# Layer 0's rows with messages, re-cut between VectorE, ScalarE, TensorE and GpSimd in a four-layer graph network

## The chip, the cores and the metric

The kernel runs on one core of one Trainium2 chip. The metric is the time of one execution on the device in microseconds. Before the change three runs gave 3677.08, 3684.54 and 3686.88 us; the median is 3684.54.

## The reference

Four graph layers with residual and layer norm on 20,000 nodes of 256 features and 5,000 edges sorted by destination. The change concerns layer 0, an attention layer (TransformerConv):

```python
q = (x @ Wq + bq).reshape(N, H, C)           # N = 20000, H = 4, C = 64
k = (x @ Wk + bk).reshape(N, H, C)
v = (x @ Wv + bv).reshape(N, H, C)
alpha = jnp.einsum('ehc,ehc->eh', q[dst], k[src]) * scale
a = softmax of alpha over the edges of each destination
msg = a[:, :, None] * v[src]
agg = jax.ops.segment_sum(msg, dst, num_segments=N)
out = agg.reshape(N, D) + (x @ Wskip + bskip)
out = jax.nn.gelu(out, approximate=False)
out = (out - mu) * jax.lax.rsqrt(var + LN_EPS) * gamma + beta_ln
# and around it, for every layer:
x = _layernorm(x + layer(x))
```

So a node that gets messages needs: attention-weighed values, their sum per destination, plus the skip product and its bias, gelu, a first layer norm with gamma and beta, the residual x, and a second layer norm.

## The kernel before

`dense` computes 10,000 nodes that have no part in any message through all four layers. `layers01` and `layers23` compute the other 10,000 slots, one slot per edge end, in rows of 500 (`C`), a row being four tiles (`J`) of 125 partitions (`R`) by 256 features (`D`). A row is a buffer of 125 x 1024 float32.

In `layers01` every engine runs its own in-order program over turns k. A table gives the turn of each piece of work: `score_turns` (layer 0 in turns 0 to 9) and `row_turns`. Rows 0 to 9 are layer 0's rows without messages (turns 2 to 11), rows 10 to 19 layer 0's rows with messages (turns 12 to 21), then layer 1's rows without messages (20 to 29) and with messages (30 to 39, turns 38 to 47). `row_in` turns a turn number into a row; `msg(r)` and `layer(r)` say what a row is. The work of one row is spread over several turns. For a layer 0 row with messages, whose turn is T:

- turn T-2: GpSimd gathers the row's own node features into `own` by four indirect DMAs (`fetch`, L1251), one per tile, after a copy of the indices (L1248); VectorE weighs the values, `ms = V * attn` (`weigh`, L1501), 125 x 1024 elements with the attention broadcast over 64 channels of each of four heads
- turn T-1: TensorE transposes `own` and then `ms` into PSUM (`turned`, L1297); ScalarE copies the transposed own row to `owT` (L1427); VectorE sums the messages per destination with a scan (`sums`, L1513), keeps the carry (L1516) and masks all but the last of a destination (L1518), into `msT`
- turn T: TensorE computes `Wskip` times the own row and adds the transposed-back sums with an identity (L1406, L1410); VectorE adds beta to `own` (`with_beta`, L1490), adds `bskip` to the product out of PSUM into `y` (L1650) and, after a drain, tells ScalarE
- turn T+1: ScalarE computes gelu from `y` into the single buffer `v` (L1435); VectorE takes the first norm's statistics of `v` (`ln_stats`, L88 and L92), GpSimd makes the reciprocal deviation (`ln_pool`, L127 and L129), VectorE subtracts the mean and applies gamma (L109), multiplies by the reciprocal deviation and adds residual plus beta (L114), and takes the second norm's statistics (L88, L92)
- turn T+2: GpSimd makes the second norm's reciprocal deviation and the bias (L127, L129, L1260, L1262), ScalarE applies it (L1476) and issues the store (L1078, L1079)

Within a turn k the order of the queues before the change is: VectorE: `weigh` of the row of turn k+2, `sums` of k+1, first norm's statistics of k-1, beta of k, L109 and L114 of k-1, L1650 of k, second norm's statistics of k-1. GpSimd: second norm of k-2, own gathers of k+2, first norm (`ln_pool`) of k-1. TensorE: transposes of k+1, product of k. ScalarE: gelu of k-1, copies of k+1, second norm of k-2 and its store. PSUM is a ring of six banks (`RING`); in these turns the two own transposes, the two message transposes and the two halves of the product take one each. `emptied` and `by_act` count which engine empties which bank.

In layer 1's rows with messages the product is a bias row, brought in by a matmul of a single row of ones (`one`, L1409), plus the identity term (L1410).

## Time and profile before

| | |
|---|---|
| median of three runs | 3684.54 us |
| the profiled execution | 3694.56 us, of which the span of instructions is 3692.7 us |
| busy: PE, PEld, DVE | 2904.5, 1987.9, 2076.9 us |
| busy: ACT, POOL | 949.4, 1990.5 us |
| instructions | 37793 |

The span starts at the first instruction; all times in the trace count from there. Engines are written PE (TensorE matmul), PEld (its weight loads), DVE (VectorE), ACT (ScalarE) and POOL (GpSimd). The stage of layer 0's rows with messages is two slices of the forty in the page, so shares of the whole span say little about it; it has to be read by stretches and by the timeline of one turn.

### The profile page before, as it was taken

The numbers are of one execution on the slowest core, as the hardware profiler recorded it, in microseconds if no ns is written. First come the engines' busy times: TensorE is split into PE (matmuls) and PEld (weight loads), VectorE is DVE, ScalarE is ACT, GpSimd is POOL, SyncE is SP. The second block draws the span as 40 slices with busy tenths as digits, with TensorE's granted clock in tenths as the row PEclk, the third lists the DMA queues.
The fourth block names the chain that finished last, engine by engine and source line by source line (L and its number), as shares of the span: only waits on it lengthen the run. The fifth ranks groups of instructions, "written<-read, shape, count | busy, mean of one in ns | idle before, by whom it ended". The sixth has DMA issues, their size and how long they took to land. (4 is left out here: it accounts for less than half of the span.)

```text
span 3692.7 us, 37793 instructions
## 1 busy us (share of the span) xinstructions
PE 2904.5 (79%) x11677; PEld 1987.9 (54%) x11677; DVE 2076.9 (56%) x4865; ACT 949.4 (26%) x1625; POOL 1990.5 (54%) x2034
## 2 busy tenths in 40 slices
PE   5685999999999948856285857897997899999421
PEld 4463565555555536646284636786663556666211
DVE  8975666666666214588626953654462441255365
ACT  0051222222222212322231112232332332222221
POOL 1505677777776357645681248743666641033586
PEclk9896999999999978868675558998998999999755
DMA  4000010010110023222440237664656765244443
GB/s 136 2 2 23 18 22 21 21 21 23 23 23 12 17 72 81 72 56 68 119 113 27 69 111 211 179 180 127 169 136 191 200 187 138 67 115 126 116 125 88
DMA packets 303166, 323.60 MB, mean 88 GB/s; under 512 B 99697, under 2 KB 254360, under 8 KB 302378
## 3 DMA queue, kind: packets, MB, share of 16 engines
q0 software_dynamic: 117120, 115.20, 12.8%
q1 hardware_dynamic: 111832, 124.56, 12.5%
q10 hardware_dynamic: 74060, 81.94, 7.5%
q8 instruction: 77, 1.26, 0.1%
q14 instruction: 77, 0.63, 0.1%
HBM read 197.20 MB, written 123.30 MB: 87 GB/s over the span
## 5 line engine op out<-in xcount | busy, mean ns | idle before, releaser
L55 PE MATMUL l_ring<-l_owT,k_W 128*128 128x500 f32 x640 | 276.6, 591 | 11.1 <-DVE l_owT L2188 11.1
L308 PE MATMUL dense_ring<-dense_g,k_W 128*128 128x500 f32 x640 | 271.5, 582 | 0.0
L2174 DVE TENSOR_TENSOR_SCAN l_agg<-l_seg,l_carry,l_ring 128x500 f32<-128x500 bf16 x140 | 167.0, 1240 | 147.3 <-PE l_ring L2015 138.2
L2015 PE MATMUL l_ring<-k_ident,l_ms 125*128 125x125 f32 x560 | 87.4, 310 | 192.2 <-DVE l_ms L2161 189.2
L1936 POOL DMA_INDIRECT l_ow<-X,l_io x160 | 202.4, 1265 | 51.2 <-issue 35.4
L55 PEld LDWEIGHTS l_ring<-l_owT,k_W 128*128 128x128 f32 x640 | 122.0, 193 | 152.3 <-issue 139.8
L374 ACT ACTIVATE dense_g<-dense_ring,k_b 128x500 f32<-128x500 f32 x160 | 108.2, 676 | 343.9 <-PE dense_ring L308 343.8
L308 PEld LDWEIGHTS dense_ring<-dense_g,k_W 128*128 128x128 f32 x640 | 121.6, 190 | 139.0 <-issue 138.0
L2098 ACT ACTIVATE l_owT<-l_ring 128x500 f32<-128x500 f32 x180 | 94.7, 585 | 385.5 <-PE l_ring L2003 381.3
L2015 PEld LDWEIGHTS l_ring<-k_ident,l_ms 125*128 125x128 f32 x560 | 74.5, 162 | 211.6 <-DVE l_ms L2161 198.8
L2003 PE MATMUL l_ring<-k_ident,l_ow 125*128 125x125 f32 x880 | 121.3, 288 | 77.0 <-DMA l_ow<-X,l_io 73.5
L2035 PE MATMUL l_ring<-k_Wself,l_owT 128*125 128x256 f32 x640 | 167.7, 403 | 8.9 <-ACT l_owT L2098 6.4
L127 POOL TENSOR_SCALAR l_n_vare<-l_n_mv 125x4 f32<-125x4 f32 x40 | 14.9, 373 | 277.9 <-issue 242.5
L2003 PEld LDWEIGHTS l_ring<-k_ident,l_ow 125*128 125x128 f32 x880 | 106.7, 150 | 95.8 <-DMA l_ow<-X,l_io 76.8
L308 PE MATMUL dense_ring<-dense_h,k_Wself 128*128 128x500 f32 x320 | 150.4, 594 | 0.4 <-ACT dense_h L374 0.4
L308 PE MATMUL dense_ring<-dense_x3T,k_W 128*128 128x500 f32 x320 | 148.2, 587 | 0.0
L65 PE MATMUL dense_pA<-k_W,dense_g 128*125 128x256 f32 x640 | 143.4, 382 | 1.5 <-ACT dense_g L374 1.5
L2052 PE MATMUL l_ring<-k_W,l_owT 128*125 128x512 f32 x320 | 144.2, 604 | 0.0
L2161 DVE TENSOR_TENSOR l_ms<-l_ms,k_norm 125x1024 f32<-125x1024 f32 (+1 forms) x30 | 47.4, 1584 | 170.6 <-DMA l_ms<-G,l_ix 73.1
L2035 PEld LDWEIGHTS l_ring<-k_Wself,l_owT 128*125 128x125 f32 x640 | 125.8, 202 | 30.4 <-ACT l_owT L2098 11.2
L2080 PE MATMUL l_ring<-k_W,l_hT 128*125 128x256 f32 x640 | 141.2, 379 | 0.0
L1476 ACT ACTIVATE l_y<-l_y,l_nm,l_nB_rstd 125x256 f32<-125x256 f32 x160 | 82.9, 589 | 218.2 <-POOL l_nm L1262 218.2
(444 smaller groups left out, 7319.3 us busy)
## 6 DMA issues: line engine op xcount, KB each, us to landing
X<-l_y ACTq DMA_DIRECT2D x40, 448.0 KB
H<-l_y ACTq DMA_DIRECT2D x40, 448.0 KB
l_ow<-H SPq DMA_DIRECT2D x40, 448.0 KB
G<-l_y ACTq DMA_DIRECT2D x20, 896.0 KB
l_ow<-G SPq DMA_DIRECT2D x20, 896.0 KB
l_own<-X SPq DMA_DIRECT2D x20, 448.0 KB
X2s<-l_ow SPq DMA_DIRECT2D x20, 448.0 KB
l_res<-X2s SPq DMA_DIRECT2D x20, 448.0 KB
```

The lines of the kernel that those rows point to most:

```text
L55: mm = e.matmul(out, w[:, k, m * P:(m + 1) * P], xT[:, k, :], start=first and k == 0, stop=last and k == blocks - 1)
L65: mm = e.matmul(out[0:R, j, :], xT[:, k, j * R:(j + 1) * R], w[:, k, :], start=k == 0, stop=k == blocks - 1)
L308: mm = e.matmul(ring[:, slot[n], 0:C], wt[:, k, m * P:(m + 1) * P], xin[:, k, :], start=k == 0, stop=k == nb - 1)
L374: e.activation(out[:, m, :], ring[:, slot[n], 0:C], f, bias=bias[:, m:m + 1]).then_inc(s_ev, 1)
L1936: e.indirect_dma_start(buf[:, j, :], None, tab, bass.IndirectOffsetOnAxis(ap=ib[:, j:j + 1], axis=0)).then_inc(s_row, 16)
L2003: mm = e.transpose(bank((n, "o", b))[:, j * R:(j + 1) * R], src[:, j, b * P:(b + 1) * P], K["ident"][0:R, 0:R])
L2015: mm = e.transpose(bank((n, "m", b))[:, j * R:(j + 1) * R], rows(ms[q % 3], n)[:, j, b * P:(b + 1) * P], K["ident"][0:R, 0:R])
L2035: mm = e.matmul(tiles((k, "M", j // 2))[:, j % 2, :], x[:, b, j * R:(j + 1) * R], w[:, b, :], start=a == 0 and b == 0, stop=a == len(terms ...
L2052: mm = e.matmul(bank((k, "M", j))[0:R, :], xT[:, b, j * R:(j + 1) * R], K["W1"][:, b, :], start=b == 0, stop=b == DB - 1)
L2080: mm = e.matmul(tiles((n, "c", j // 2))[:, j % 2, :], hT[n % 2][:, b, j * R:(j + 1) * R], w[:, b, :], start=b == 0, stop=b == nb - 1)
L2098: e.activation(owT[n % 2][:, b, :], bank((n, "o", b))[:, 0:C], ACT.Copy).then_inc(s_ea, 1)
L2174: e.tensor_tensor_scan(a[:, b, :], sg[:, c * C:(c + 1) * C], bank((n, "m", b))[:, 0:C], carry[:, b:b + 1], ALU.mult, ALU.add).then_inc(s_e ...
```

## The change

It calls the rows of layer 0 with messages `early` and gives them another path:

- weighing moves from VectorE to ScalarE: sixteen activations of 64 columns (four tiles by four heads), each with its attention column as a per-partition scale; they wait for `s_attn`, given at the end of the first softmax
- the bias `bskip` is added by TensorE: one matmul of one row of ones by 256 columns per tile opens the sum, then the two skip matmuls of 256 columns, then the two identity terms. Layer 1's bias is also one matmul of 256 columns instead of two of 128
- gelu reads the product from PSUM, in two halves of 512 columns, into `v`; VectorE's addition of `bskip` and its signal are gone, and ScalarE empties these banks
- VectorE starts a turn with `head`: statistics of the first norm and L109's subtraction and gamma; then `sums`; then `tail`: beta, the multiplication by the reciprocal deviation, the residual; then the second norm's statistics
- GpSimd computes the first norm's reciprocal deviation before the gathers, not after them

```diff
+    def early(r):
+        return msg(r) and layer(r) == 0
...
     def by_act(use):
+        if use[1] == "R":
+            return early(use[0])
...
+                rp = row_in.get(k - 1)
+                if rp is not None and early(rp):
+                    ln_pool(e, K, LA[rp % 2], rp // 2 + 1)
                 r = row_in.get(k + 2)
                 if r is not None and layer(r) == 0:
...
-                rp = row_in.get(k - 1)
-                if rp is not None:
+                if rp is not None and not early(rp):
                     ln_pool(e, K, LA[rp % 2], rp // 2 + 1)
...
+                        if msg(r):
+                            e.matmul(out, one[0:1, :], K["bias1" if layer(r) else "bskip"][0:1, :], start=True, stop=False)
+                            for b in range(DB if layer(r) == 0 else 0):
+                                e.matmul(out, owT[r % 2][:, b, cols], K["Wskip"][:, b, :], start=False, stop=False)
                         for m in range(DB if msg(r) else 0):
-                            here = slice(m * P, (m + 1) * P)
-                            if layer(r) == 0:
-                                for b in range(DB):
-                                    e.matmul(out[:, here], owT[r % 2][:, b, cols], K["Wskip"][:, b, here],
-                                             start=b == 0, stop=False)
-                            else:
-                                e.matmul(out[:, here], one[0:1, :], K["bias1"][0:1, here], start=True, stop=False)
-                            mm = e.matmul(out[:, here], aT[:, m, cols], K["ident"][:, :], start=False, stop=True)
+                            mm = e.matmul(out[:, m * P:(m + 1) * P], aT[:, m, cols], K["ident"][:, :], start=False,
+                                          stop=m == DB - 1)
...
+                if rp is not None and early(rp):
+                    if early(rp - 1):
+                        e.wait_ge(s_vf, rp - half)
+                    else:
+                        e.wait_ge(s_free, rp)
+                    for b in range(2):
+                        e.wait_ge(s_R, summed[rp] - 1 + b)
+                        e.activation(v[:, 2 * b:2 * b + 2, :], tiles((rp, "R", b)), ACT.Gelu).then_inc(s_ea_, 1)
...
+                r = row_in.get(k + 2)
+                if r is not None and early(r):
+                    q, n = row_use(r), r % half
+                    e.wait_ge(s_attn, 1)
+                    e.wait_ge(s_Tm, q - 2)
+                    for j in range(J):
+                        for h in range(4):
+                            here, c = slice(h * 64, (h + 1) * 64), n * J + j
+                            a = e.activation(ms[q % 3][:, j, here], V[:, c, here], ACT.Copy, scale=attn[:, h, c:c + 1])
+                    a.then_inc(s_w, 1)
...
+            def head(r):
+                L, t = LA[r % 2], r // 2 + 1
+                empty(e, (r, "R", 1))
+                ln_stats(e, L, t, v)
+                y_free(e, r)
+                wait(e, L["s_var"], t)
+                for j in range(J):
+                    ins = e.scalar_tensor_tensor(out=y[r % YS][:, j, :], in0=v[:, j, :], scalar=L["mv"][:, j, 0:1],
+                                                 in1=K["gamma0"][:, :], op0=ALU.subtract, op1=ALU.mult)
+                ins.then_inc(s_vf, 1)
+
+            def tail(r):
+                L, t = LA[r % 2], r // 2 + 1
+                own_there(e, r)
+                e.wait_ge(s_To, r + 1)
+                with_beta(r)
+                e.drain()
+                e.wait_ge(L["s_rstd"], t)
+                for j in range(J):
+                    ins = e.scalar_tensor_tensor(out=y[r % YS][:, j, :], in0=y[r % YS][:, j, :],
+                                                 scalar=L["rstd"][:, j:j + 1], in1=own[r % OWN][:, j, :], op0=ALU.mult,
+                                                 op1=ALU.add)
+                ins.then_inc(s_free, 1)
...
             for k in range(-1, END + 2):
+                rp = row_in.get(k - 1)
+                if rp is not None and early(rp):
+                    head(rp)
                 r = row_in.get(k + 2)
-                if r is not None and msg(r):
+                if r is not None and msg(r) and layer(r) == 1:
                     weigh(r)
...
                 r = row_in.get(k)
-                if r is not None:
+                if r is not None and not early(r):
                     own_there(e, r)
...
-                if rp is not None:
+                if rp is not None and early(rp):
+                    tail(rp)
+                elif rp is not None:
                     src = v if layer(rp) == 0 else y[rp % YS]
...
-                if r is not None and (layer(r) == 0 or msg(r)):
+                if r is not None and (layer(r) == 0 or msg(r)) and not early(r):
                     y_free(e, r)
```

## Rows read from the trace of the kernel before

**Rows 1.** Sums by stretch: each engine's busy us, granted PE clock, DMA share, GB/s.

```profile
1643.60:1647.20 3.60, 3.56 (x17) 3.56 (x18) 3.31 (x9) 1.68 (x3) 0.00 (x0) 0.50 0.00 0
1647.20:1652.60 5.40, 5.34 (x49) 5.15 (x47) 5.14 (x10) 2.40 (x5) 4.05 (x7) 1.00 0.00 0
...
1661.50:1741.40 79.90, 46.70 (x322) 45.75 (x321) 69.60 (x160) 20.43 (x36) 46.03 (x55) 0.78 0.25 66
...
2030.00:2180.00 150.00, 114.56 (x342) 81.11 (x342) 136.19 (x330) 22.82 (x44) 41.48 (x66) 0.50 0.22 62
```

**Rows 2.** Timeline of one turn on VectorE: start, us, operation, idle before and releaser.

```profile
1629.52 1.41 DVE L88 BATCH_NORM_STATS2 l_nB_stats<-l_y 125x6 f32<-125x256 f32 x4 [0.18 <-issue]
...
1631.33 1.19 DVE L1501 TENSOR_TENSOR l_ms<-l_V,l_attn 125x1024 f32<-125x1024 f32 x1
1632.61 2.40 DVE L1513 TENSOR_TENSOR_SCAN l_msT<-l_seg,l_carry,l_ring 128x500 f32<-128x500 bf16 x2
...
1636.47 1.40 DVE L88 BATCH_NORM_STATS2 l_nA_stats<-l_v 125x6 f32<-125x256 f32 x4
...
1642.57 1.68 DVE L114 SCALAR_TENSOR_TENSOR l_y<-l_y,l_nA_rstd,l_own 125x256 f32<-125x256 f32 x4 [1.25 <-POOL l_nA_rstd L129]
1644.16 1.28 DVE L1650 TENSOR_TENSOR l_y<-l_ring,k_bskip 125x512 f32<-125x512 f32 x2
1645.62 1.41 DVE L88 BATCH_NORM_STATS2 l_nB_stats<-l_y 125x6 f32<-125x256 f32 x4 [0.18 <-issue]
```

**Rows 3.** Timeline of GpSimd: the same turn, turn 21, and layer 1's first gather.

```profile
1631.57 1.03 POOL L127 TENSOR_SCALAR l_nB_vare<-l_nB_mv 125x4 f32<-125x4 f32 x1 [5.14 <-DVE l_nB_mv L92]
...
1634.79 1.35 POOL L1251 DMA_INDIRECT l_own<-in_x_dram,l_io  x1 [0.32 <-POOL l_io L1248]
...
1639.47 1.35 POOL L1251 DMA_INDIRECT l_own<-in_x_dram,l_io  x1 [0.30 <-issue]
1640.89 0.51 POOL L127 TENSOR_SCALAR l_nA_vare<-l_nA_mv 125x4 f32<-125x4 f32 x1
...
1757.04 0.23 POOL L127 TENSOR_SCALAR l_nB_vare<-l_nB_mv 125x4 f32<-125x4 f32 x1 [5.47 <-DVE l_nB_mv L92]
...
1790.84 0.37 POOL L1248 COPY l_im<-k_m1s 125x4 uint32<-125x4 uint32 x1
```

**Rows 4.** Timeline of VectorE in turn 23, where these steps follow one another.

```profile
1778.87 1.23 DVE L1490 TENSOR_TENSOR l_own<-l_own,k_beta 125x1024 f32<-125x1024 f32 x1
1780.01 1.67 DVE L109 SCALAR_TENSOR_TENSOR l_y<-l_y,l_nA_mv,k_gamma 125x256 f32<-125x256 f32 x4
1781.75 1.67 DVE L114 SCALAR_TENSOR_TENSOR l_y<-l_y,l_nA_rstd,l_own 125x256 f32<-125x256 f32 x4
1783.51 1.41 DVE L88 BATCH_NORM_STATS2 l_nB_stats<-l_y 125x6 f32<-125x256 f32 x4
```

**Rows 5.** Timeline of TensorE: this stage, a skip product, and layer 1's weight loads.

```profile
1424.92 3.62 PE L1400 MATMUL l_ring<-k_Wskip,l_owT 128*125 128x256 f32 x16
...
1643.64 1.93 PE L1297 MATMUL l_ring<-k_ident,l_own 125*128 125x125 f32 x8 [5.82 <-DMA l_own<-in_x_dram,l_io]
...
1647.58 0.38 PE L1410 MATMUL l_ring<-k_ident,l_msT 128*125 128x128 f32 x2
1647.80 0.60 PE L1406 MATMUL l_ring<-k_Wskip,l_owT 128*125 128x128 f32 x4
...
2060.49 0.49 PEld L1409 LDWEIGHTS l_ring<-k_bias,l_one 1*125 1x125 f32 x2 [0.23 <-issue]
```

**Rows 6.** ScalarE: groups by line (busy, mean ns) and timeline of pointer-scaled activations.

```profile
L2115 ACT ACTIVATE l_ow<-l_ow,k_self 125x512 f32<-125x512 f32 x40 | 25.6, 710 | 7.7 <-ACT l_y L2144 5.4 <-issue 2.2
L2115 ACT ACTIVATE l_t<-l_ow,k_self 125x256 f32<-125x256 f32 x40 | 17.1, 496 | 27.1 <-DMA l_ow<-X,l_io 16.5 <-issue 4.8 <-PE l_ring L2003 2.0
...
1634.37 2.07 ACT L1476 ACTIVATE l_y<-l_y,l_nm,l_nB_rstd 125x256 f32<-125x256 f32 x4 [2.94 <-POOL l_nm L1262]
...
2871.22 1.70 ACT L2115 ACTIVATE l_t<-l_ow,k_self 125x256 f32<-125x256 f32 x4 [10.77 <-DMA l_ow<-X,l_io]
```

More of the change, by code:

```diff
@@ L1191, in layers01 @@
             "s_w", "s_ag", "s_R", "s_u", "s_g", "s_free", "s_nrm"))
+        s_vf, s_attn = sem("s_vf"), sem("s_attn")
         s_sv, s_sp, s_sub, s_exp, s_zero = (sem(n) for n in ("s_sv", "s_sp", "s_sub", "s_exp", "s_zero"))
@@ L1430, in _ @@
                 rp = row_in.get(k - 1)
-                if rp is not None and layer(rp) == 0:
+                if rp is not None and early(rp):
[6 more added lines that the diff above has]
+                        e.activation(v[:, 2 * b:2 * b + 2, :], tiles((rp, "R", b)), ACT.Gelu).then_inc(s_ea_, 1)
+                if rp is not None and layer(rp) == 0 and not msg(rp):
                     e.wait_ge(s_u, rp + 1)
@@ L1490, in with_beta @@
                 e.tensor_tensor(own[r % OWN][:], own[r % OWN][:], wide(K[f"beta{layer(r)}"][:, :]), ALU.add)
+            def head(r):
[20 more added lines that the diff above has]
+                ins.then_inc(s_free, 1)
             def weigh(r):
-                q, n, l = row_use(r), r % half, layer(r)
-                h = 4 * (l + 1)
+                q, n, h = row_use(r), r % half, 8
                 e.wait_ge(s_Tm, q - 2)
-                if l:
-                    e.wait_ge(s_ea_, emptied[2 * half - 1, "v", 1][1])
+                e.wait_ge(s_ea_, emptied[2 * half - 1, "v", 1][1])
                 rows = [t[:, :, :].rearrange("p j (h c) -> p j h c", h=h)
@@ L1582, in softmax @@
                 e.tensor_copy(attn[:, 0:h, :], adP[0:R, 0:g * HT].rearrange("p (h t) -> p h t", h=h))
-                e.drain()
+                e.drain().then_inc(s_attn, 1)
             e.memset(crow[:], 0.0)
@@ L1608, in _ @@
                     sums(r)
-                rp = row_in.get(k - 1)
-                if rp is not None:
+                if rp is not None and not early(rp):
                     if layer(rp) == 0:
@@ L1639, in _ @@
                         with_beta(r)
-                if rp is not None:
+                if rp is not None and early(rp):
+                    tail(rp)
+                elif rp is not None:
                     src = v if layer(rp) == 0 else y[rp % YS]
```

## The prediction, made before the changed kernel was run

> **What bounds the kernel now.** I read the page first, then the sums by stretch, then the timeline of one turn, engine by engine. The change touches layer 0's rows with messages, turns 12 to 21 of `layers01`, which lie between about 1588 and 1766 us. In the five whole turns from 1661.5 to 1741.4 us VectorE is busy 69.6 of 79.9 us, TensorE 46.7, GpSimd 46.0, ScalarE 20.4 [rows 1]: a turn is 15.98 us and VectorE has 13.9 us of work in it. Its one real idle stretch is the wait of L114 for the reciprocal deviation that GpSimd computes (1.25 us) [rows 2]. GpSimd is late there because `ln_pool` stands behind four row gathers (1634.79 to 1640.82) [rows 3]. TensorE waits for those same gathers (5.82 us before the transposes at 1643.64) but has time: its products end before VectorE comes to them. So VectorE in order of its queue, with GpSimd's gathers just behind it, sets the turn.
>
> Is the stretch itself on the path? GpSimd's first gather of layer 1 (its copy at 1790.84) follows directly on its `ln_pool` of turn 24 [rows 3], which follows VectorE's statistics; it waits for no store. So what the stretch gains, the rest starts earlier, and nothing behind it absorbs that.
>
> **VectorE, a steady turn (13 to 19).** Leaves: the weighing L1501 with its gap, 1631.33 to 1632.61, 1.28 us; the sum L1650 with its drain, 1644.16 to 1645.62, 1.46 us; the wait, 1.25 us, since `ln_pool` now stands ahead of the gathers [rows 2, 3]. What stays is put in a new order:
> - second norm's statistics (L88, L92), 1629.52 to 1631.33: 1.81
> - first norm's statistics, now followed at once by their reader: 1.81 plus about 0.17 for the wait on the last aggregate: 1.98
> - L109, 1780.01 to 1781.75: 1.74 [rows 4]
> - `sums`, 1632.61 to 1636.47: 3.86 [rows 2]
> - beta with a drain behind it, 1.23 and a gap: 1.27 [rows 4]
> - L114 up to the next statistics, 1781.75 to 1783.51: 1.76 [rows 4]
>
> Sum 12.42 us. That is VectorE's floor. Now everything else becomes nearly as late.
>
> **GpSimd.** L127 of the second norm takes 1.03 us beside the weighing and 0.23 where VectorE runs statistics [rows 3]; the weighing is gone, so that chain takes 0.23 + 1.04 + 0.2 + 0.24 and gaps, 2.0 us. First norm's chain 1.7 (0.51 beside L109, then 1.1 and gaps), copy and gap 0.5, four gathers 6.1 (1634.79 to 1640.82 and some extra port time). That is 10.3 of 12.4 us: it fits. The reordering has a price: the gathers are issued behind the first norm's chain. Counting from the start of the new `head`: statistics ready 1.9, GpSimd free of the second norm at 2.2, `rstd` at 4.0, gathers 4.5 to 10.7, rows there 2.8 later as before (1640.82 to 1643.64 [rows 3, 5]): 13.5 us. Already 1.1 us inside the next turn.
>
> **TensorE.** Own transposes and message transposes: from 1643.64 to 1647.0, 3.4 us at the granted clock of 0.50, i.e. 1.2 GHz; at 2.4 GHz about half, 1.9 with waits. The product of a row, at 2.4 GHz: skip terms 3.4 (16 records took 3.62 in L1400), identity terms 16 records at just under 0.11 = 1.7 (two take 1647.58 to 1647.80), new one-row bias, 256 columns wide, 8 records at twice that = 1.7 [rows 5]. No row has a one-row matmul in this stretch, but layer 1 has them (L1409): there every load starts 0.22 to 0.23 us after the one before it has ended, 0.72 us for a matmul that streams 0.43 [rows 5]. I take that for each change between one row and 128 rows, 8 in a row of the kernel: 1.8 us at the low clock, between 0 and that at the high one, I take 1.2. Product: 8.0 us at 2.4 GHz against 5.3 before, 15.4 at 1.2 GHz. Before, the clock was 0.50 for the first 3.6 us of a burst and 1.00 for the rest, and it fell in the idle stretch [rows 1]. With the burst grown to 10 to 12 us of a 12.5 us turn, the idle stretch shrinks from 6 us to 1 or 2, which keeps the clock up at least in part.
>
> The Trainium skill (TensorE: Matmul & The Clock Gate, Step-by-step) says that weight loads are pulled ahead of running matmuls where row groups don't conflict or where they go into the background buffer. L1409's gaps [rows 5] show no such thing between 1 and 128 rows, and I follow the row; by the rule the product would be 6.8 us and the end some 3 us earlier than forecast, if the product binds at all.
>
> **ScalarE.** The gelu of 1024 columns becomes two of 512 from PSUM, about 1.2 us. Weighing becomes 16 activations of 64 columns with a pointer scale. The nearest rows are L2115: 0.496 us for 256 columns, 0.710 for 512, so 0.84 ns per column and 0.335 for 64; four of 256 take 1.70, so each follows 0.40 after the last, and 64 columns would follow every 0.24 [rows 6]: 16 x 0.24 = 3.9 us. Bounds: 3.9, and 6.4 if none is shorter than the 256-column one. Busy 1.2 + 1.05 (copies) + 3.9 + 2.1 + 0.9 (issues of the store) = 9.1 of 12.4 us.
>
> **The three loops of two turns** (head, gathers of row K+2, back to head), from 13.5:
> - by `sums`: transposes 1.9 to 3.5, then 3.86 + 1.27 + 1.76 + 1.81 = 8.7: 24.1 to 25.7, per turn 12.05 to 12.85
> - by the product: transposes, 8.0 to 8.6, last gelu 0.8: 24.2 to 26.4, per turn 12.1 to 13.2
> - by ScalarE: transposes of own rows 1.9, copies 1.05, weighing 3.9, second norm 2.1, store 0.9, gelu 1.2: 24.6, per turn 12.3; with 6.4 for the weighing 13.5
>
> All three lie around VectorE's 12.42, so jitter of one is not covered by another. I take 12.8 a turn: 7 x (15.98 - 12.8) = 22.3 us.
>
> **Ends.** Turns 10 and 11 lose only the weighing: 1.1 and 1.0. The ScalarE weighing of the first row ends about when the transposes for it begin, nothing is lost. Turn 12 loses the weighing, beta and L1650 and keeps GpSimd's old order: 2.3. Turn 20 had no weighing: 13.4 to 12.8, 0.6. Turn 21 is 12.42 - 3.86 = 8.6 against 9.5: 0.9. Turn 22 has `head` and beta of the last row beside its own L1634 and beta: 11.0 against 9.5, a loss of 1.5. Sum 4.4 us. In layer 1 the bias becomes one matmul of 256 columns instead of two; VectorE runs back to back there (136 of 150 us busy) [rows 1] and TensorE has slack, so 0; if that cover failed it would be a gain below 2 us a row. The store by the ScalarE queue is issued later in its turn, but the next user of that buffer is a turn away.
>
> Total 26.7 us. The profiled execution is 3694.6, so 3668; the median of the runs shown lies 10.0 below it, so **3658 us**. 0.3% of the kernel, about what a measurement can tell from no change, is 11 us.
>
> **Rivals.**
> 1. *TensorE takes VectorE's place in part*: the product runs often at 1.2 GHz, a turn is 13.5 to 15.5. For it: the stretch of layer 1 where L1409 alternates with L1410 shows 0.50 throughout although TensorE is busy 114.6 of 150 us [rows 1]. Against: there 128-column matmuls lose 0.29 of every 0.72 us; here more than 85% would still be streaming, behind transposes that alone preceded the rise before. At 14.5: 7 x 1.5 + 4.4 = 15 us, 3670. Chance 0.14.
> 2. *The same mechanism decides*: the one-row bias keeps the clock at 0.50 all the time. Then TensorE needs 3.5 + 15.4 = 18.9 us a turn, more than the old turn; it gets slower from the point where transposes and product together pass 16 us, i.e. where less than about 0.4 of the product runs at the high clock. Nine turns at +2.9 against 3.9 at the ends: +22, 3707 us. Chance 0.05.
> 3. *ScalarE binds*: 16 short activations cost as much as wide ones, 13.5 a turn: 7 x 2.5 + 4.4 = 22, 3663. The Trainium skill (ScalarE: Activation LUTs, Rules for kernel authors) says to multiply on VectorE, not on ScalarE; weighing does cost 3.9 for 1.19 us of VectorE. Followed, it would mean that the move loses; by the rows it lands on an engine that is busy 20.4 of 79.9 us. Chance 0.06.
> 4. *The change doesn't do what it says*: waits by counts (both halves of the gelu, `s_vf`) tie ScalarE and VectorE so that the turn stays near 15.5, or a later stage absorbs the gain: 3678 to 3686. The gather's start at 1790.84 speaks against. Chance 0.06.
>
> Forecast (12.4 to 13.2 a turn, 3655 to 3661): 0.69. Range: 3648, the floor of 12.42 (4.4 + 24.9 = 29 us) and a run's spread of 5 us, up to 3672, which takes in rivals 1 and 3 and leaves out 2 and 4. Faster by over 0.3% (below 3673.5): 0.87. Within: 0.07. Slower: 0.06.
>
> **What would show it.** Turn length 12.4 to 13.2 us between second-norm statistics; no wait of L114 for GpSimd; L127 back to 0.2 to 0.5 us; 16 activations in about 3.9 us; gathers starting about 4.5 us after the head's statistics; product 8 us with the clock mostly 1.00. It would be wrong if VectorE waits over 1 us a turn, for `s_R` by way of the gelu or for transposes: then the granted clock and the gaps between one-row and 128-row loads say why.

## The result, and the profile after

The changed kernel takes 3671.03 us, median of 18 runs (3660.94 to 3685.99), against 3684.4 (3677.08 to 3692.48, 18 runs) of the kernel before on the same chip; ratio 0.9967, 95% interval 0.9957 to 0.9977. By the ratio that is a gain of 12 us, by the two medians 13.4; 26.7 were forecast. Its profiled execution spans 3668.9 us.

The stretch that changed is read best alone: from the copy of the attention (VectorE) to the statistics of the 13th second norm, 185.6 us before and 176.1 after. Turn by turn, from one second-norm statistics to the next, in us:

| turn | 11 | 12 | 13 | 14 | 15 | 16 | 17 | 18 | 19 | 20 | 21 | 22 |
|---|---|---|---|---|---|---|---|---|---|---|---|---|
| before | 15.9 | 15.9 | 16.1 | 15.9 | 15.9 | 16.2 | 15.9 | 15.9 | 15.9 | 13.5 | 9.5 | 9.5 |
| after | 14.9 | 14.5 | 12.4 | 12.4 | 18.2 | 12.4 | 16.8 | 13.4 | 18.6 | 14.5 | 8.7 | 10.9 |

So the forecast turn exists, and beside it stand turns longer than any of before. First a short one, VectorE's timeline of the kernel after (start, us, operation; it answers to [rows 2]):

```profile
1628.11 1.41 DVE L88 BATCH_NORM_STATS2 l_nB_stats<-l_y 125x6 f32<-125x256 f32 x4
...
1629.91 1.37 DVE L88 BATCH_NORM_STATS2 l_nA_stats<-l_v 125x6 f32<-125x256 f32 x4
...
1631.86 1.67 DVE L1523 SCALAR_TENSOR_TENSOR l_y<-l_v,l_nA_mv,k_gamma 125x256 f32<-125x256 f32 x4
1633.62 2.40 DVE L1559 TENSOR_TENSOR_SCAN l_msT<-l_seg,l_carry,l_ring 128x500 f32<-128x500 bf16 x2
...
1637.48 1.22 DVE L1514 TENSOR_TENSOR l_own<-l_own,k_beta 125x1024 f32<-125x1024 f32 x1
1638.77 1.67 DVE L1535 SCALAR_TENSOR_TENSOR l_y<-l_y,l_nA_rstd,l_own 125x256 f32<-125x256 f32 x4
1640.54 0.75 DVE L88 BATCH_NORM_STATS2 l_nB_stats<-l_y 125x6 f32<-125x256 f32 x2
```

No step waits, and 1640.54 - 1628.11 = 12.43 us, the floor of 12.42 that the prediction summed. GpSimd and ScalarE in the same stretch (they answer to [rows 3] and [rows 6]):

```profile
1630.16 0.23 POOL L127 TENSOR_SCALAR l_nB_vare<-l_nB_mv 125x4 f32<-125x4 f32 x1 [3.85 <-DVE l_nB_mv L92]
...
1634.10 1.35 POOL L1257 DMA_INDIRECT l_own<-in_x_dram,l_io  x1 [0.32 <-POOL l_io L1254]
...
1638.96 1.39 POOL L1257 DMA_INDIRECT l_own<-in_x_dram,l_io  x1 [0.30 <-issue]
```

```profile
1645.16 3.92 ACT L1479 ACTIVATE l_ms<-l_V,l_attn 125x64 f32<-125x64 f32 x16
...
1659.93 0.60 ACT L1444 ACTIVATE l_v<-l_ring 125x512 f32<-125x512 f32 x1 [5.57 <-PE l_ring L1415]
```

L127 takes 0.23 us instead of 1.03, the gathers start 4.2 us after the first norm's statistics, and the weighing takes 3.92 us. The last row is where the time stays: the gelu's second half waits 5.57 us for the product. TensorE around it (it answers to [rows 5]):

```profile
1643.10 1.07 PE L1305 MATMUL l_ring<-k_ident,l_own 125*128 125x125 f32 x8 [3.62 <-DMA l_own<-in_x_dram,l_io]
1644.01 1.67 PE L1305 MATMUL l_ring<-k_ident,l_ms 125*128 125x125 f32 x8
1645.61 1.21 PE L1411 MATMUL l_ring<-k_bskip,l_one 1*125 1x256 f32 x2
1646.75 2.07 PE L1413 MATMUL l_ring<-k_Wskip,l_owT 128*125 128x256 f32 x4
1648.62 1.06 PE L1415 MATMUL l_ring<-k_ident,l_msT 128*125 128x128 f32 x4
1649.61 1.21 PE L1411 MATMUL l_ring<-k_bskip,l_one 1*125 1x256 f32 x2
...
1657.59 0.81 PE L1411 MATMUL l_ring<-k_bskip,l_one 1*125 1x256 f32 x2
1658.33 1.13 PE L1413 MATMUL l_ring<-k_Wskip,l_owT 128*125 128x256 f32 x4
1659.30 0.60 PE L1415 MATMUL l_ring<-k_ident,l_msT 128*125 128x128 f32 x4
```

A product tile (four in a row of the kernel) takes 1649.61 - 1645.61 = 4.00 us here, and 2.12 where the clock is high. The sums by stretch show the clock (TensorE alone: length, busy, granted clock, DMA share, GB/s):

```profile
1638.40:1643.20 4.80, 1.18 (x9) 1.00 0.53 154
1643.20:1644.40 1.20, 1.20 (x11) 0.92 0.00 0
1644.40:1657.60 13.20, 13.20 (x38) 0.50 0.31 78
1657.60:1662.00 4.40, 4.40 (x29) 0.97 0.00 0
...
1703.20:1719.20 16.00, 16.00 (x47) 0.50 0.24 66
```

It was 1.00 in the idle stretch, fell behind it, while the transposes ran, and then stayed at 0.50 (1.2 GHz) for 13.2 us in which TensorE was never idle. Then it came back: three tiles of this row took 4.00 us and the fourth 2.1, so the whole product took 14.1 us (1645.61 to 1659.73). The last row shows the longest such stretch of this execution, the one that makes the turn of 18.6 us: 16.0 us of unbroken work at 0.50. VectorE's waits between 1622 and 1730 us (engine, tile and line, what it waited for, us in total, times, longest):

```profile
DVE l_nA_stats L88 <- ACT l_v L1444: 15.8, 3, 6.1
DVE l_y L114 <- POOL l_nA_rstd L129: 2.2, 1, 2.2
DVE l_msT L1559 <- PE l_ring L1305: 1.1, 1, 1.1
```

Three waits of 15.8 us for the gelu are the three long turns.

### The profile page after: what moved, and what is told of

The parts are those of the page before. It is cut to its first block and busy times, and to the rows that moved or that the text cites. A ratio compares the mean times of both kernels' runs of the same rounds, so it can differ in the third digit from the quotient of the medians.

```text
span 3668.9 us, 37603 instructions
## 1 busy us (share of the span) xinstructions
PE 2917.4 (80%) x11517; PEld 1972.5 (54%) x11517; DVE 2047.4 (56%) x4835; ACT 988.8 (27%) x1795; POOL 1986.7 (54%) x2034
## 3 DMA queue, kind: packets, MB, share of 16 engines
q1 hardware_dynamic: 111832, 124.56, 12.6%
q8 instruction: 76, 1.25, 0.1%
## 5 line engine op out<-in xcount | busy, mean ns | idle before, releaser
L127 POOL TENSOR_SCALAR l_n_vare<-l_n_mv 125x4 f32<-125x4 f32 x40 | 12.5, 312 | 266.3 <-issue 227.1
L529 POOL DMA_INDIRECT dense_spb<-list,dense_idxp x80 | 105.1, 1314 | 57.6 <-POOLq L526 39.3
```

The source lines that it names most:

```text
L529: e.indirect_dma_start(spb[:, c:c + 1], None, S["list"], bass.IndirectOffsetOnAxis(ap=idxp[:, c:c + 1], axis=0)).then_inc(s_sp, 16)
```

## The experiments

Each kernel was timed 6 to 12 times (the changed one 18 times at first) beside the kernel before on the same chip. The kernel before took 3690.24 us beside no bias, bias of 125 rows, filler and bias on VectorE; 3683.93 beside the four others with 125 rows; 3686.14 beside the last three and the changed kernel again. "Stage" is the stretch of 185.6 us before and 176.1 after. Outside it the profiled executions scatter although the code there is the same: the attention copy comes between 1579.7 and 1590.5 us, and the stretch behind the last second norm of this loop lasts 1503 to 1521 us. So the stage and the ratio are compared, not the spans. Each stage is read from a single execution, and the two of the changed kernel differ by 10 us; a smaller difference between two stages shows little by itself, and has to be borne out by the waits in the trace or by the ratios.

| kernel | median us | ratio, 95% | stage us | turns 13 to 19 |
|---|---|---|---|---|
| changed | 3671.03 | 0.9967 (0.9957 to 0.9977) | 176.1 | 12.4 12.4 18.2 12.4 16.8 13.4 18.6 |
| changed, again | 3671.25 | 0.9965 (0.9949 to 0.9982) | 166.0 | 12.4 13.5 12.7 14.0 13.0 12.4 13.1 |
| no bias | 3661.3 | 0.993 (0.9905 to 0.9954) | 164.4 | 12.4 13.3 14.6 12.5 14.8 12.5 14.6 |
| bias of 125 rows | 3666.37 | 0.9938 (0.9917 to 0.9959) | 162.2 | 12.4 13.1 14.0 12.4 13.6 12.4 14.6 |
| filler | 3663.45 | 0.9929 (0.9909 to 0.995) | 165.4 | 12.4 13.6 12.7 12.9 13.3 13.3 13.1 |
| bias on VectorE | 3672.0 | 0.9954 (0.9938 to 0.997) | 173.4 | 13.7 13.7 14.4 14.4 14.7 13.7 14.7 |
| 125 rows, messages first | 3656.46 | 0.9931 (0.9916 to 0.9947) | 157.8 | 12.4 12.4 12.4 13.2 12.7 13.2 12.4 |
| 125 rows, gathers first | 3660.67 | 0.9938 (0.9922 to 0.9954) | 166.5 | 13.8 13.8 13.8 13.8 14.0 13.8 13.8 |
| 125 rows, both orders | 3664.42 | 0.9951 (0.9932 to 0.997) | 165.7 | 13.8 13.8 13.8 13.8 14.0 13.8 13.8 |
| 125 rows, weighing on VectorE | 3672.46 | 0.9967 (0.9955 to 0.9978) | 170.5 | 13.6 14.0 14.0 14.0 14.1 14.0 14.0 |
| messages first alone | 3669.11 | 0.9961 (0.9944 to 0.9979) | 163.1 | 12.4 12.4 12.4 13.7 12.7 14.7 12.4 |
| bias in halves | 3682.85 | 0.999 (0.9969 to 1.001) | 193.2 | 12.4 13.1 22.4 13.4 12.7 13.4 13.7 |
| messages first, filler | 3654.61 | 0.9914 (0.9888 to 0.994) | 159.6 | 12.4 12.4 12.4 12.4 12.7 12.5 12.8 |

**No bias.** The one-row matmuls leave, the skip term starts each tile.

```diff
-e.matmul(out, one[0:1, :], K["bias1" if layer(r) else "bskip"][0:1, :], start=True, stop=False)
+if layer(r) == 1:
+    e.matmul(out, one[0:1, :], K["bias1"][0:1, :], start=True, stop=False)
```

> Leaves out the bias of layer 0's skip product for rows with messages (the first skip matmul opens the sum), so the output lacks bskip in those rows; all else as in the changed kernel. Theory A (the one-row bias matmuls, with a weight load exposed at each change between 1 and 128 rows, hold TensorE at 1.2 GHz once it has fallen there): per tile 1.5 us at the high clock instead of 2.12, the clock rises again within the transposes or the first tile, every turn 13 to 19 is 12.4 to 12.6 us, no wait for gelu; about 3653 us, 17 less than the changed kernel. Rival B (the gathers, issued later, and the chain through ScalarE set the turn whatever the product costs): every other turn stays at 17 to 18 us, 3668 to 3672 us.

The waits for the gelu are gone and the ratio is 0.993, its interval clear of the changed kernel's 0.9957 to 0.9977. What is left is one kind of wait, VectorE for transposed messages: 7.1 us in six waits, which is why the turns of 12.4 to 12.6 us that were expected did not all come. The granted clock of 1628 to 1728 us is only 0.81 here, and was 0.77 in the kernel before: a low clock costs nothing by itself while the product at that clock still ends in time. That the one-row term costs the time is shown, but not whether by its work, by its clock or by its two extra changes of shape.

**Bias of 125 rows.** The same sum from a matmul of all rows: `flat` holds 1/125 everywhere and the bias stands in each of 125 rows. As many columns stream as before, and only the form of the matmul differs.

```diff
-e.matmul(out, one[0:1, :], K["bias1" if layer(r) else "bskip"][0:1, :], start=True, stop=False)
+e.matmul(out, flat[:, :], K["bias1" if layer(r) else "bskip"][:, :], start=True, stop=False)
```

> The bias stays on TensorE, 256 columns per tile as before, but the stationary operand has 125 rows of 1/125 and the moving one the 125 equal rows of the bias, so no matmul has a single row. Theory A1 (the single row and its exposed loads are the cause, not the columns): loads overlap again, a tile takes 1.7 to 1.8 us at the high clock and about 3.4 at the low one, the clock rises within 4 to 6 us of a burst; turns 12.4 to 13.5 us, about 3655 us. Rival A2 (the added columns are the cause, rows don't matter): a tile takes 2.1 and 4.0 us as before, long turns of 17 to 18 us remain, about 3670 us.

Timeline and sums by stretch of this kernel, TensorE (the sums: PE, PEld, DVE, ACT, POOL busy, clock, DMA share, GB/s):

```profile
1652.16 1.55 PE L1305 MATMUL l_ring<-k_ident,l_own 125*128 125x125 f32 x8 [3.35 <-DMA l_own<-in_x_dram,l_io]
1653.51 1.88 PE L1305 MATMUL l_ring<-k_ident,l_ms 125*128 125x125 f32 x8
1655.17 1.02 PE L1411 MATMUL l_ring<-k_bskip,l_flat 125*125 125x256 f32 x2
1656.03 1.03 PE L1413 MATMUL l_ring<-k_Wskip,l_owT 128*125 128x256 f32 x4
1656.90 0.60 PE L1415 MATMUL l_ring<-k_ident,l_msT 128*125 128x128 f32 x4
1657.34 0.60 PE L1411 MATMUL l_ring<-k_bskip,l_flat 125*125 125x256 f32 x2
```

```profile
1652.10:1656.00 3.90, 3.84 (x18) 3.68 (x19) 2.15 (x6) 2.25 (x8) 3.12 (x6) 0.57 0.00 0
1656.00:1662.80 6.80, 6.71 (x39) 5.84 (x37) 6.46 (x10) 5.24 (x17) 3.87 (x3) 1.00 0.40 92
```

The idle stretch is about as long (3.35 us against 3.62), and the clock falls as well; but here it is back at 1.00 in the first product tile (the tile takes 1657.34 - 1655.17 = 2.17 us), and no wait for the gelu is left. A tile takes 1.73 to 1.74 us where the one-row form takes 2.12, at the same clock. In the five traces with 125-row matmuls no stretch at 0.50 in turns 13 to 19 lasted over 7 us. In the three with the one-row bias, whole tiles and no filler (the changed kernel twice, and messages first alone) there are stretches of 10, 10, 14 and 17 us beside short ones, with TensorE at work in all of them but the first 0.8 us of the longest. (Bias on VectorE has one of 10 us too, but TensorE idles in half of it.) The ratio of 0.9938 alone would not decide it, since its interval overlaps the changed kernel's by 0.0002.

**Filler.** The one-row bias stays; six matmuls of 256 columns follow each product and write a PSUM tile that nobody reads.

```diff
+if early(r):
+    e.wait_ge(s_attn, 1)
+    for _ in range(6):
+        e.matmul(adP[:, 0:D], K["Wskip"][:, 0, 0:P], K["Wskip"][:, 0, :], start=True, stop=True)
```

> The changed kernel with six matmuls of 128 rows by 256 columns into an unused PSUM bank behind each product of layer 0's rows with messages; they compute nothing that is used, and at the high clock take about 2.6 of the 3.6 us in which TensorE waits for the own rows. Theory A (it is the clock's fall in that idle stretch that costs): the clock stays at 1.00 from turn 13 or 14 on, every later turn is 12.4 us, product 8.5 us; about 3655 us. Rival C (the longer product itself is late, whatever the clock): the filler makes TensorE later still, long turns of 17 us and more, 3675 us or above.

Sums of 1628 to 1728 us, first of the changed kernel and then of this one, and this one's wait for the gelu:

```profile
1628.00:1728.00 100.00, 88.68 (x376) 66.32 (x376) 78.28 (x197) 55.22 (x167) 57.41 (x75) 0.78 0.23 63
...
1628.00:1728.00 100.00, 95.55 (x494) 74.38 (x494) 89.96 (x214) 56.20 (x163) 64.19 (x78) 0.98 0.31 83
...
DVE l_nA_stats L88 <- ACT l_v L1448: 0.2, 1, 0.2
```

TensorE does 2.7 us more in a row of the kernel, and the kernel gets faster: 0.9929, with an interval clear of the changed kernel's. The clock is 0.98 instead of 0.78 and VectorE waits 0.2 us in all for the gelu instead of 15.8. So it is the clock, not the work. The two traces alone would not show that, as a second execution of the changed kernel (below) also has hardly any such wait; the ratios do. The time expected for the three kernels so far, about 3655 us, was not reached by any (3661 to 3666): the waits for messages, 4.4 to 7.1 us, were still there, and the kernel before took 3690 us on this chip instead of 3684.

**Bias on VectorE**, the part on the bias undone.

```diff
-e.activation(v[:, 2 * b:2 * b + 2, :], tiles((rp, "R", b)), ACT.Gelu).then_inc(s_ea_, 1)
+e.activation(v[:], y[rp % YS][:], ACT.Gelu).then_inc(s_g, 1)
...
-if r is not None and (layer(r) == 0 or msg(r)) and not early(r):
+if r is not None and (layer(r) == 0 or msg(r)):
```

> Undoes one part: bskip is added by VectorE out of PSUM at the end of its turn and gelu reads that sum from SBUF, as before the change; skip matmuls of 256 columns, weighing on ScalarE, head first and GpSimd's order stay. Theory A: VectorE's turn is 12.4 + 1.5 = 13.9 us, TensorE's product is 5.1 us and never late, every turn 13.9 to 14.1; 7 turns of 0.9 us less than the changed kernel's 14.9 and the ends as they are: 3664 to 3666 us. Rival B: long turns remain as in the changed kernel and the sum costs its 1.5 us a turn on top, 3680 us.

The sum costs what it did before: 13.7 us for the short turn (12.4 + 1.3), 14.2 on the average. 0.9954 cannot be told from the 0.9967 of the changed kernel: the bias on TensorE gave back what it took off VectorE, by the clock as the traces have it.

**Bias in halves.** Each tile in two halves of 128 columns with a bias matmul each: the same columns, four changes between one row and 128 rows instead of two.

```diff
-e.matmul(out, one[0:1, :], K["bias1" if layer(r) else "bskip"][0:1, :], start=True, stop=False)
+here = slice(m * P, (m + 1) * P)
+e.matmul(out[:, here], one[0:1, :], K["bias1" if layer(r) else "bskip"][0:1, here], start=True, stop=False)
```

> The changed kernel with every product tile made in two halves of 128 columns, each with a one-row bias matmul of its own, skip terms and identity term: the same columns and the same sums, but four changes a tile between one row and 128 rows instead of two. Theory A (each change exposes a weight load): a tile costs about 0.3 to 0.5 us more at either clock, 2.5 us at 2.4 GHz and 4.5 at 1.2 GHz; a product row 9.5 to 10.5 us at the best and 18 at 1.2 GHz; long turns are more frequent or longer, turns 13 to 19 at 15.5 to 16.5 us on the average, 3675 to 3685 us, about the kernel before. Rival A2 (loads don't matter, only the columns that stream): tile and time as in the changed kernel.

Its TensorE timeline at the low clock:

```profile
1638.58 0.79 PE L1412 MATMUL l_ring<-k_bskip,l_one 1*125 1x128 f32 x2
1639.30 1.22 PE L1415 MATMUL l_ring<-k_Wskip,l_owT 128*125 128x128 f32 x4
1640.31 0.63 PE L1417 MATMUL l_ring<-k_ident,l_msT 128*125 128x128 f32 x2
1640.87 0.79 PE L1412 MATMUL l_ring<-k_bskip,l_one 1*125 1x128 f32 x2
```

A half takes 2.29 us here and 1.26 at the high clock, so a tile 4.58 and 2.52 against 3.99 and 2.12. Two more changes cost 0.59 and 0.40, and the 125-row form, with two fewer, saves 0.58 (3.41, two tiles of the kernel with 125 rows and messages first, against 3.99) and 0.39: about 0.29 us a change at 1.2 GHz and 0.2 at 2.4, from either side. Rival A2 falls. The turns have one of 22.4 us, and turns 21 and 22 grow to 18.5 and 20.7; the ratio of 0.999 is no gain that can be told.

**The changed kernel again.**

> The changed kernel itself once more, on the chip of the runs beside it. Theory A (whether a product burst runs at 1.2 or 2.4 GHz is decided anew in each idle stretch of TensorE): the times agree with the first measurement (3667 to 3674 against 3684 to 3690 of before), but the long turns of 17 to 19 us stand at other places or in another number; turns 13 to 19 sum to 98 to 108 us. If the pattern is fixed by the schedule instead, the same turns are long again, to 0.3 us.

The median agrees, but between 1622 and 1730 us this execution shows only one slow tile where the first showed eight (3.99 us each), and no turn above 14.1 between 13 and 19: the pattern is not set by the schedule. Their sum is 91.1 us, below the 98 expected. What VectorE waits for is the transposed messages, and hardly the gelu:

```profile
DVE l_msT L1559 <- PE l_ring L1305: 6.1, 4, 2.7
...
DVE l_nA_stats L88 <- ACT l_v L1444: 0.4, 2, 0.2
```

That the clock makes the difference between executions is borne out by all of them. Of the first 18, the two with the lowest granted clock over the whole execution (0.858 and 0.859) are the two slowest, 3685.99 and 3683.72 us, and the four with 0.866 or more took 3660.9 to 3666.7. Of these 12, the two lowest (0.860 and 0.861) took 3681.7 and 3680.6 us, and the three with 0.868 or more 3657.7 to 3663.4. The correlation of time and clock is -0.85 and -0.95; in the 29 executions of the kernel before it is -0.54. The granted clock here is that of the whole execution, of which this stage is a twentieth.

The TensorE timeline and sums by stretch of this execution show a burst that went the other way:

```profile
1635.50 1.86 PE L1305 MATMUL l_ring<-k_ident,l_own 125*128 125x125 f32 x8 [5.03 <-DMA l_own<-in_x_dram,l_io]
1637.15 1.87 PE L1305 MATMUL l_ring<-k_ident,l_ms 125*128 125x125 f32 x8
1638.96 0.71 PE L1411 MATMUL l_ring<-k_bskip,l_one 1*125 1x256 f32 x2
```

```profile
1633.00:1637.00 4.00, 1.50 (x8) 0.83 0.13 36
1637.00:1639.00 2.00, 2.00 (x11) 0.50 0.00 0
1639.00:1647.00 8.00, 8.00 (x38) 1.00 0.40 109
```

TensorE was idle for longer, 5.03 us, and the clock fell as the transposes began; under the transposes alone it came back, and the product ran at 1.00. In the slow burst it was still high for the first transposes (1.07 us for eight, here 1.86), fell behind them, and the one-row product followed. Which of the two comes differs between executions.

**Messages first.** The four lines move behind the transposes of the weighed messages of row K+1. What is left above 12.43 us with 125-row matmuls is the wait for transposed messages (5.6 us, four times): TensorE's queue has the own rows' transposes, which wait for gathers, ahead of them.

```diff
-if r is not None and layer(r) == 0:
-    own_there(e, r)
-    turned((r, "x", 0), own[r % OWN], 0)
-    turned((r, "x", 1), own[r % OWN], 1).then_inc(s_To, 1)
...
+if r is not None and layer(r) == 0:
+    own_there(e, r)
+    turned((r, "x", 0), own[r % OWN], 0)
+    turned((r, "x", 1), own[r % OWN], 1).then_inc(s_To, 1)
```

> e2_full_rows with one more edit: in a turn TensorE transposes the weighed messages of row K+1 before the gathered own rows of row K+2. In e2 VectorE waited four times, up to 2.3 us (5.6 us in all), for transposed messages that stood ready weighed but were queued behind the own rows' transposes, which wait for the gathers; turns 13 to 19 lasted 12.4 to 14.6 us. Theory A (what is left over VectorE's 12.4 us is this queueing behind the gathers): those waits fall under 1 us in all, turns 13 to 19 are 12.4 to 12.8 us, the stretch from the attention copy to the 13th second norm is 157 to 160 us against 162.2, and the time is 3 to 5 us below e2's, about 3662 against 3690 of before. Rival D (TensorE's product or ScalarE binds as well): messages no longer wait, but the weighing, which waits for the own rows' copies in ScalarE's queue, or the product, comes as late as before; the wait moves to the gelu or to the weighed messages with 4 to 6 us in all, and the time is that of e2 within 1 us.

The waits fall to 1.2 us, the stage to 157.8, turns 13 to 19 to 12.68 on the average; the stage gains 27.8 us on before, and the ratio of 0.9931 is 25 us. Theory A holds; rival D's 4 to 6 us at the gelu did not come. Against the 125-row kernel the ratios overlap (0.9931 and 0.9938). So it is shown that the order takes away the wait for messages; that it gains the 4.4 us between the two stages is likely and not shown.

**Messages first alone** (one-row bias kept).

> The changed kernel with the one-row bias as it is, and only the order on TensorE altered: transposes of the weighed messages of row K+1 before the own rows of row K+2. Theory A: the messages no longer wait for gathers (1 to 2 us less in all), and the idle stretch now lies between the message transposes and the own rows' transposes, shortly before the product; the clock falls there as before and a one-row product at 1.2 GHz still takes 16 us, so long turns stay: turns 13 to 19 at 14 to 14.8 us on the average, 3665 to 3670 us. If the order alone were the cause of the missing gain and the one-row bias harmless, it gives what both together gave: turns of 12.7, 3656 to 3659 us.

The wait for messages is gone, 6.6 us for the gelu are left (longest 3.3); 0.9961 is the changed kernel's. The turns (13.0 on the average) came out shorter than the 14 expected: here, too, an execution decides how often the clock is low.

**Messages first with filler** (one-row bias kept).

> The changed kernel with messages transposed first and, behind each product, six matmuls of 256 columns that write a PSUM tile nobody reads (they add 2.7 us of work to each row on TensorE and leave the output as it is). The one-row bias stays. Theory A (the one-row bias is harmful only by way of the clock): the added matmuls hold the clock up at 0.95 or more in this stretch, the product row stays at 8.5 us, and with the messages first the turns are 12.4 to 13.2 us; 3656 to 3662 us, as with 125-row bias matmuls, though TensorE has more to do. If the one-row loads themselves cost turn time, turns stay at 13.3 or more and the time at 3663 or above.

Waits of VectorE and sums of 1628 to 1728 us:

```profile
DVE l_nA_stats L88 <- ACT l_v L1448: 0.4, 2, 0.2
```

```profile
1628.00:1728.00 100.00, 98.79 (x520) 77.45 (x519) 93.36 (x231) 57.88 (x167) 62.31 (x83) 1.00 0.34 89
```

TensorE is busy throughout at 1.00 and VectorE 93%. The turns are 12.4 to 12.8 and the ratio is 0.9914 (0.9888 to 0.994), the lowest of all, though its interval overlaps that of the kernel with 125 rows and messages first. The kernel with messages first alone, on the same chip, differs from it by the filler and nothing else: 3669.11 us against 3654.61, and the intervals don't overlap. That is the plainest test of the clock here. With the clock held, the one-row bias costs no turn time.

**Gathers first**, GpSimd's order of before, with 125-row matmuls, and then with the messages first as well.

```diff
-rp = row_in.get(k - 1)
-if rp is not None and early(rp):
-    ln_pool(e, K, LA[rp % 2], rp // 2 + 1)
...
-if rp is not None and not early(rp):
+rp = row_in.get(k - 1)
+if rp is not None:
```

> e2_full_rows with GpSimd's order as it was before the change: the four gathers of row K+2 are issued ahead of the first norm's small chain (ln_pool), not behind it. Theory A: the gathers start about 1.5 us earlier and so do the own rows' transposes, so the waits for transposed messages shrink from 5.6 us to about 1 to 2; but ln_pool now starts only when the fourth gather has been issued, some 9 to 10.5 us into the turn, and L114's counterpart needs it at 10.7: it waits 0 to 0.8 us a turn. Net: turns 12.4 to 13.2, within 3 us of e2. By the change's own reason for the order (the wait of 1.25 us for the reciprocal deviation comes back in full): turns 13.5 to 13.8, 3 to 5 us slower than e2.

> e2_full_rows with both edits: messages transposed before own rows, and gathers ahead of the first norm's chain on GpSimd. If the late gathers matter only by what is queued behind them on TensorE (theory A), the earlier gathers bring nothing more once the messages stand first: no faster than e8, and slower by what the wait for the reciprocal deviation costs, 0 to 5 us. If the product or ScalarE bind by way of the own rows (rival D), the earlier gathers do help here and it is 2 to 4 us faster than e8.

Both have the same row among VectorE's waits, and it is the only one over 0.4 us:

```profile
DVE l_y L1533 <- POOL l_nA_rstd L129: 9.9, 7, 1.4
```

1.4 us in each turn, 13.8 us: in VectorE's turn GpSimd's order is worth what the prediction read from the wait of 1.25 us in [rows 2]. The 0 to 0.8 us expected were too small: `ln_pool` starts 10.65 us into the turn (1645.41 - 1634.76), about where it was expected, but its two steps take 1.3 us more before VectorE can go on. With that wait in place the order on TensorE brings nothing (166.5 and 165.7). By the time of whole executions gathers first can't be told from the 125-row kernel (both 0.9938). One reason stands in the traces: with `ln_pool` ahead, the gathers start later, and VectorE waits 5.6 us for transposed messages; with the gathers ahead it has no such wait.

**Weighing on VectorE**, with 125-row matmuls.

```diff
-a = e.activation(ms[q % 3][:, j, here], V[:, c, here], ACT.Copy, scale=attn[:, h, c:c + 1])
...
-if r is not None and msg(r) and layer(r) == 1:
+if r is not None and msg(r):
```

> e2_full_rows with the weighing of layer 0's messages moved back to VectorE (one multiplication of two operands in a turn, 1.28 us with its gap) and off ScalarE (16 activations, 3.9 us). Theory: VectorE's floor rises from 12.4 to 13.7 us a turn, GpSimd's first step after the second norm's statistics takes about 1.0 us again beside it instead of 0.2, waits for TensorE vanish under the higher floor: turns 13 to 19 at 13.7 to 14.2 where e2 has 13.2 on the average, 5 to 8 us slower than e2 in all with the turns at the ends. Rival (ScalarE binds, rival 3 of the prediction): with 3.9 us off ScalarE nothing is lost, the time is e2's or better.

The turn is 13.95 us on the average, the stage 8.3 us longer than with the weighing on ScalarE, and the ratio 0.9967 against 0.9938, about 11 us of time though the intervals overlap by 0.0004: the rival falls. One part missed: L127 stays at 0.23 us, because the multiplication runs beside the copy ahead of the gathers, which takes 1.11 us instead:

```profile
1645.41 0.23 POOL L127 TENSOR_SCALAR l_nA_vare<-l_nA_mv 125x4 f32<-125x4 f32 x1
...
1646.81 1.11 POOL L1254 COPY l_io<-k_nodeU 125x4 uint32<-125x4 uint32 x1
```

## Why the prediction was wrong

- *VectorE's floor*, 12.42 us: 12.43. Right, and each leaving part was confirmed by itself: weighing +1.2 in the shortest turn when put back, bias +1.3, GpSimd's order +1.4.
- *GpSimd and ScalarE*: L127 at 0.23 us, gathers 4.2 us after the head's statistics for 4.5, own rows at TensorE 13.2 us after them for 13.5 (1643.10 - 1629.91), weighing 3.92 us for 3.9. Right; rival 3 falls.
- *The size of the product*: 8.0 us at 2.4 GHz was 8.5 (four tiles of 2.12); for 15.4 at 1.2 GHz four slow tiles would make 16.0, though no row of this kernel had more than three of them in turns 13 to 19 of either execution. The term that was too small is the exposed load at a change between one row and 128: 0.15 us at the high clock, measured 0.2; 0.22 at the low, measured 0.29, which is also what the prediction's own row for L1409 gives (0.72 less 0.43) where it took the gap between the loads. The Trainium skill (TensorE: Matmul & The Clock Gate, Step-by-step) says that weight loads are pulled ahead of running matmuls where row groups don't conflict or where they go into the background buffer. The tiles of 1.73, 2.12 and 2.52 us with none, two and four changes show that at these changes they are not.
- *The step that failed*: "With the burst grown to 10 to 12 us of a 12.5 us turn, the idle stretch shrinks from 6 us to 1 or 2, which keeps the clock up at least in part." The idle stretch was still 3.62 us ahead of the slow burst shown, and 3.83 ahead of the next, since it ends with the gathers, 13.2 us after the head, and not with the turn; the clock fell right behind it; and the argument against rival 1, that more than 85% of a one-row tile streams and so the clock comes back as it did before [rows 1], does not hold: it stayed at 0.50 for 13.2 and once for 16.0 us of unbroken work. With 125-row matmuls behind an idle stretch about as long it was back within the first tile, and with filler matmuls it hardly fell. Rival 1 is what happened, with its place and its mechanism; it was given 0.14. That its time fits so well (3670 forecast for it, 3671 measured) is partly luck: its long turns are single ones of 16.8 to 18.6 us among short ones and not an even 14.5, the first execution has 14.9 on the average and the second, where the clock hardly cost anything, 13.0. The measured time lies just inside the stated range because that range took rival 1 in. (Its lower end, by its own terms of 29, 10.0 and 5 us off 3694.6, would be 3651 and not 3648.)
- *The loop by `sums`* was forecast at 12.05 to 12.85. In the second execution the clock cost little, and messages waited 6.1 us; the turns were 13.0 on the average. Own and message transposes took 3.5 us with the clock low (1635.50 to 1638.96), the upper end of that term, and stand behind the gathers; that TensorE's order put the messages there was in the sum and was not weighed as something that could be otherwise.
- *Ends*: turn 11 gained 1.0 as forecast, turn 12 1.4 for 2.3, turn 20 lost 1.0 for a gain of 0.6 (with 125 rows and messages first, 12.9, the gain is there), turn 21 gained 0.8 for 0.9, turn 22 lost 1.4 for 1.5; that is the first execution, and in the second turn 20 lost 2.0 and turn 21 lost 1.3. Nothing behind the stage took the gain back: from the 13th second norm's statistics to the last of this loop it is 399.3 us before, 399.5 after and 398.8 in the second execution, so layer 1's wider bias matmul gave nothing, as forecast.

In sum the profiled stage gained 9.5 us in one execution and 19.6 in the other, and the time 12 us by the ratio of the first measurement and 13 by that of the second. With the clock and TensorE's order mended the stage gains 27.8, which is the size that was forecast for the change itself. How long or how short an idle stretch has to be for the clock to fall ahead of the transposes or behind them stays open; no run varied it alone.

## What to carry to other kernels

Before work moves to an engine that "has time", cost it at the engine's worst clock, and ask what the clock does in the idle stretch ahead of it: here a product of 14.1 us, with three of its four tiles at the low clock, in a turn of 12.4 us sat behind a 3.6 us wait. A bias by a one-row matmul is not the cheap form it looks: the same sum with all rows streams as many columns, saves 0.4 to 0.6 us a tile and lets the clock recover. In a queue, what is ready goes ahead of what waits for a gather. Where a stage depends on the clock, take the profile of a kernel twice before you price a part from it.

## What the runs showed of the hardware

- A change between matmuls of one row and of 125 or 128 rows cost about 0.2 us at 2.4 GHz and 0.29 at 1.2 GHz, measured with none, two and four changes a tile.
- TensorE busy without a gap at 1.2 GHz need not get its clock back soon: 13.2 and 16.0 us with a one-row matmul in every tile, and in other bursts of the same form the clock was back within the first tile; with 125-row ones it came back before the end of the first tile in the burst shown, and one whole tile at 3.41 us, in each of two bursts, is the most that its sibling with messages first shows.
- More work made the kernel faster: 2.7 us of unread matmuls a row raised the clock from 0.78 to 0.98, and with the messages first from 0.88 to 1.00, which took the ratio from 0.9961 to 0.9914, the lowest of all kernels tried.
- Two executions of the same kernel differed by 10 us in this stage (176.1 and 166.0), with 0.78 and 0.93 of the clock granted in 1628 to 1728 us.
